# Loads issued in pieces between the first gathers, one-hots kept in PSUM, and narrower target windows for part of the sorted edges

### Which function is being tuned?

```python
dst = jnp.minimum((6250 * jax.random.uniform(key, (200000,)) ** 2.0).astype(jnp.int32), 49999)
_o = jnp.argsort(dst, stable=True); src = src[_o]; dst = dst[_o]
...
# layer 0: per edge, rows of x at src, times the 4 attributes of the edge, summed by dst, small products, relu
ss, vv = (s[src], v[src])
m = jnp.concatenate([out0, out1.reshape(-1, 3 * MUL1)], axis=1)   # linear in ss, vv and sh
m_agg = jax.ops.segment_sum(m, dst, num_segments=n)
...
# layer 1: rows of the first layer's result at src, times weights made from edge_attr_10, summed by dst
h = jax.nn.relu(edge_length_embedded @ W_fc1 * (1.0 / np.sqrt(N_BASIS))) * RELU_GAIN
w = h @ W_fc2 * (1.0 / np.sqrt(N_RADIAL))
m0 = w0 * y0 * e0; m1 = (w1 * y0)[:, :, None] * e1[:, None, :]; ...
s0 = jax.ops.segment_sum(m0, edge_dst, num_segments=N) * inv; ...
```

### What was edited?

Three things. The large loads at the beginning are cut into pieces and issued inside the loop, each after the rows of a certain block have landed (`after_rows`). The unscaled one-hot of a block is written to the block's own PSUM bank behind its sums, and the counts it is compared with lie in PSUM too; SBUF keeps only the four scaled ones. And a block's window is 16 targets wide up to block 260 of the 522 and 24 up to block 384 in the first layer, 16 in the first 40 of 87 iterations in the second layer, and 32 elsewhere; targets outside a narrower window are marked as outside 32.

```diff
+NARROW, MIDDLE = (16, 260), (24, 384)
+FIRST_W = NARROW[0]
...
-        hot = [carve(K * 5 * W).rearrange("p (k j n) -> p k j n", k=K, j=5) for _ in range(2)]
+        hot = [carve(K * 4 * W) for _ in range(2)]
...
+        counts = [banks[s][:, (5 + K) * W:(6 + K) * W] for s in range(2)]
+        def hots(s, w):
+            return hot[s][:, 0:K * 4 * w].rearrange("p (k j n) -> p k j n", k=K, j=4)
+        def onehot(s, w):
+            return banks[s][:, 5 * W:5 * W + K * w].rearrange("p (k n) -> p k n", k=K)
+        def width(b):
+            return next((w for w, until in (NARROW, MIDDLE) if b + HB < until), W)
...
-            body(0, True, False, None)
+            body(0, True, False, None, FIRST_W, FIRST_W)
             with engine.Fori(1, EARLY) as i:
-                body(i, False, False, None)
+                body(i, False, False, None, FIRST_W, FIRST_W)
             before_flags()
             found = found or load_flags(engine)
             _, late, in_order = found
             with engine.If(in_order):
-                body(EARLY, False, False, 0)
+                body(EARLY, False, False, 0, W, FIRST_W)
                 with engine.Fori(EARLY + 1, ITERS - 1) as i:
-                    body(i, False, False, i - EARLY)
-                body(ITERS - 1, False, True, NE - 1)
+                    body(i, False, False, i - EARLY, W, W)
+                body(ITERS - 1, False, True, NE - 1, W, W)
...
-        def onehots(dve, dst, t):
-
-            return dve.tensor_tensor(dst[:, :, 0, :], iota[:].rearrange("p (o n) -> p o n", o=1).to_broadcast([P, K, W]),
-                                     rel[:, bass.ds(t, K)].rearrange("p (k o) -> p k o", o=1).to_broadcast([P, K, W]), ALU.is_equal)
-
-        def scaled_onehots(dve, dst, t, built, c):
+        def attr(t, w):
+            return sh[:, bass.ds(t, K), :].rearrange("p k (j o) -> p k j o", o=1).to_broadcast([P, K, 4, w])
+        def onehots(dve, s, t, w):
+            return dve.tensor_tensor(onehot(s, w), counts[s][:, 0:w].rearrange("p (o n) -> p o n", o=1).to_broadcast([P, K, w]),
+                                     rel[:, bass.ds(t, K)].rearrange("p (k o) -> p k o", o=1).to_broadcast([P, K, w]), ALU.is_equal)
+        def scaled_onehots(dve, s, t, built, c, w):
             dve.wait_ge(built, c + 1)
-            return dve.tensor_tensor(dst[:, :, 1:5, :], dst[:, :, 0:1, :].to_broadcast([P, K, 4, W]), attr(t), ALU.mult)
+            return dve.tensor_tensor(hots(s, w), onehot(s, w).rearrange("p k (j n) -> p k j n", j=1).to_broadcast([P, K, 4, w]), attr(t, w), ALU.mult)
...
+        def sum_bank(s, w):
+            return banks[s][:, 0:4 * w], banks[s][:, 4 * w:5 * w]
+        def add_sums(dve, c, bank, base, summed, added, w):
             dve.wait_ge(summed, c)
             if not early(c, 2):
                 dve.wait_ge(added, c - 1)
-            dst = acc[:, :, bass.ds(base, W)]
-            dve.tensor_tensor(dst, dst, bank[:, 0:5 * W].rearrange("p (j n) -> p j n", j=5), ALU.add).then_inc(added, 1)
+            dst = acc[:, :, bass.ds(base, w)]
+            dve.tensor_tensor(dst, dst, bank[:, 0:5 * w].rearrange("p (j n) -> p j n", j=5), ALU.add).then_inc(added, 1)
...
+        REL_CUTS = (SOON, (SOON + TILES) // 2, TILES)
+        SH_AT = (9, 11, 13, 15, 17)
+        SH_CUTS = [SOON + n * (TILES - SOON) // len(SH_AT) for n in range(len(SH_AT))] + [TILES]
...
-                sp.dma_start(dst_rows.bitcast(I32), a["dst"].rearrange("(p b e) -> p b e", p=ITERS, b=U)).then_inc(dst_loaded, 16)
-                sp.dma_start(dst_front.bitcast(I32), a["dst"][0:HT * P].rearrange("(p k e) -> p k e", p=HB, k=K)).then_inc(dst_loaded, 16)
-                sp.dma_start(rel[:, 0:HT].bitcast(I32), a["dst_tiles"][:, 0:HT]).then_inc(rel_loaded, 16)
-                sp.dma_start(rel[:, SOON:].bitcast(I32), a["dst_tiles"][:, SOON:]).then_inc(rel_loaded, 16)
+                sp.wait_ge(soon_loaded, 32)
+                sp.dma_start(dst_front.bitcast(I32), a["dst"][0:HT * P].rearrange("(p k e) -> p k e", p=HB, k=K)).then_inc(dst_front_loaded, 16)
+                sp.dma_start(rel[:, 0:HT].bitcast(I32), a["dst_tiles"][:, 0:HT]).then_inc(rel_front_loaded, 16)
+                sp.wait_ge(mins_front_found, 1)
+                sp.dma_start(mins_dram.rearrange("(p k) -> p k", p=HB), tile_mins).then_inc(mins_front_stored, 16)
+                sp.wait_ge(mins_front_stored, 16)
+                sp.dma_start(mins_b, mins_dram.rearrange("(o t) -> o t", o=1).to_broadcast([P, HT])).then_inc(mins_front_loaded, 16)
+                sp.dma_start(src_t.rearrange("p (g t) -> p g t", t=H), a["src"][0:LIST0].rearrange("g p t -> p g t")).then_inc(src_front_loaded, 16)
+                def after_rows(b):
+                    sp.wait_ge(gathered[0][b % U], b // U * (16 * K) + 16 * K)
...
-                sp.wait_ge(bases_found, 1)
-                sp.dma_start(base_dram.rearrange("(p b) -> p b", p=ITERS), bmin_i).then_inc(bases_stored, 16)
-                sp.wait_ge(bases_stored, 16)
-                sp.dma_start(base_b, base_dram.rearrange("(o b) -> o b", o=1).to_broadcast([P, BLOCKS])).then_inc(bases_loaded, 16)
-                sp.dma_start(base_row, base_dram.rearrange("(o b) -> o b", o=1)).then_inc(bases_loaded, 16)
-
-                sp.wait_ge(mins_front_found, 1)
-                sp.dma_start(mins_dram.rearrange("(p k) -> p k", p=HB), tile_mins).then_inc(mins_front_stored, 16)
-                sp.dma_start(sh[:, SOON:], a["sh"][:, SOON:]).then_inc(sh_rest_loaded, 16)
-                sp.dma_start(sh[:, 0:HT], a["sh"][:, 0:HT]).then_inc(sh_rest_loaded, 16)
-                sp.dma_start(src_t.rearrange("p (g t) -> p g t", t=H), a["src"][0:LIST0].rearrange("g p t -> p g t")).then_inc(src_front_loaded, 16)
-                sp.wait_ge(mins_front_stored, 16)
-                sp.dma_start(mins_b, mins_dram.rearrange("(o t) -> o t", o=1).to_broadcast([P, HT])).then_inc(mins_front_loaded, 16)
-                radial_in(0)
...
+                def load_dst(n):
+                    lo, hi = n * (ITERS // 2), (ITERS // 2, ITERS)[n]
+                    sp.dma_start(dst_rows[lo:hi].bitcast(I32), a["dst"][lo * U * BE:hi * U * BE].rearrange("(p b e) -> p b e", p=hi - lo, b=U))\
+                      .then_inc(dst_loaded, 16)
+                def load_rel(n):
+                    lo, hi = REL_CUTS[n:n + 2]
+                    sp.dma_start(rel[:, lo:hi].bitcast(I32), a["dst_tiles"][:, lo:hi]).then_inc(rel_loaded, 16)
+                def load_sh(n):
+                    lo, hi = SH_CUTS[n:n + 2]
+                    sp.dma_start(sh[:, lo:hi], a["sh"][:, lo:hi]).then_inc(sh_rest_loaded, 16)
+                def bases_out():
+                    sp.wait_ge(bases_found, 1)
+                    sp.dma_start(base_dram.rearrange("(p b) -> p b", p=ITERS), bmin_i).then_inc(bases_stored, 16)
+                    sp.wait_ge(bases_stored, 16)
+                    sp.dma_start(base_row, base_dram.rearrange("(o b) -> o b", o=1)).then_inc(bases_loaded, 16)
+                    sp.dma_start(base_b, base_dram.rearrange("(o b) -> o b", o=1).to_broadcast([P, BLOCKS])).then_inc(bases_loaded, 16)
...
+                    if b in (1, 2):
+                        after_rows(b)
+                        load_dst(b - 1)
+                    if b == 3:
+                        after_rows(b)
+                        sp.dma_start(sh[:, 0:HT], a["sh"][:, 0:HT]).then_inc(sh_front_loaded, 16)
+                    if b in (4, 6):
+                        after_rows(b)
+                        load_rel(b // 2 - 2)
+                    if b == 8:
+                        bases_out()
+                    if b in SH_AT:
+                        after_rows(b)
+                        load_sh(SH_AT.index(b))
+                    if b == 12:
+                        radial_in(0)
...
+                act.wait_ge(bases_found, 1)
...
+                    relative(0, HB, base_b)
+                    relative(HB + SHORT, BLOCKS, base_b)
+                    dve.drain()
+                    for lo, hi, w in ((0, NARROW[1] * K, NARROW[0]), (NARROW[1] * K, MIDDLE[1] * K, MIDDLE[0])):
+                        dve.tensor_scalar(outside[:, lo:hi], rel[:, lo:hi], float(w), float(W - w), ALU.is_ge, ALU.mult)
+                    dve.drain()
+                    dve.tensor_tensor(rel[:, 0:MIDDLE[1] * K], rel[:, 0:MIDDLE[1] * K], outside, ALU.add)
+                    dve.drain().then_inc(rel_all_found, 1)
...
-                        dve.wait_ge(acc_zeroed, 2)
+                        dve.wait_ge(acc_zeroed, 4)
                     if b == HEAVY_AT - 1:
                         dve.wait_ge(acc_zeroed, 6)
+                    if b == SHORT - 1:
+                        dve.wait_ge(sh_rest_loaded, 16 * len(SH_AT))
...
+                        find_mins()
+                    if b == 1:
                         find_limits()
-                    if b == 3:
+                    if b == 4:
                         find_bases()
-                    if b == 4:
```

(91 more changed lines are left out.)

2 lines of the change are left out of this document (removed).

### What does the profiler show before the change?

One profiled execution on the slowest core, in us unless ns is written; L12 is line 12 of the kernel. 1 busy time (PEld: TensorE's weight loads), 2 busy tenths in 40 slices (PEclk: granted clock), 3 DMA queues, 4 the chain that ended last, 5 costly groups with the idle time before them and its releaser, 6 DMA issues.

```text
span 3673.2 us, 103762 instructions
## 1 busy us (share of the span) xinstructions
PE 3284.9 (89%) x36530; PEld 2887.7 (79%) x36530; DVE 2154.3 (59%) x5634; ACT 1360.2 (37%) x3786; POOL 2730.3 (74%) x2840
## 2 busy tenths in 40 slices
PE   3888999999999977778999999999999999999998
PEld 3877889888888866657777777777888888888887
DVE  4444455566666644445666666666666666666665
ACT  3777788866666532211111111111222222222222
POOL 4777777777777777776777777777777777777775
PEclk7899999999999986778999999999999999999998
DMA  4333444445555543332333333333333333333332
GB/s 105 79 80 80 122 105 122 119 118 133 137 135 131 145 116 91 96 93 67 78 78 78 77 78 78 78 78 77 82 86 86 85 85 85 84 85 85 85 85 66
DMA packets 384095, 346.68 MB, mean 94 GB/s; under 512 B 156396, under 2 KB 338041, under 8 KB 383642
## 3 DMA queue, kind: packets, MB, share of 16 engines
q0 software_dynamic: 135648, 231.69, 26.4%
q1 hardware_dynamic: 245617, 111.47, 12.3%
q10 hardware_dynamic: 2592, 0.36, 0.1%
HBM read 319.14 MB, written 24.07 MB: 93 GB/s over the span
## 4 chain that ended last, share of the span: by engine, by line
POOL 47%; issue 26%; PE 17%; DMA 4%; DVE 2%; ACT 2%; POOLq 1%; DVEq 0%; SPq 0%; ACTq 0%
POOL work L333 47%; PE psum_all L387 4%; PE psum_all L1219 3%; PE psum_all L1238 3%; PE psum_all L391 2%; PE psum_all L1225 2%; DMA work<-in_x,idx 2%; DMA work<-y_dram,idx 2%; PE psum_all L516 1%; ACT acc L290 1%; ACT work L1088 1%; PE psum_all L398 1%; PE psum_all L535 1%; DVE work L377 0%; PE psum_all L394 0%
## 5 line engine op out<-in xcount | busy, mean ns | idle before, releaser
L333 POOL DMA_INDIRECT work<-y_dram,idx x1566 | 1497.8, 956 | 486.1 <-issue 445.3
L333 POOL DMA_INDIRECT work<-in_x,idx x1260 | 1227.5, 974 | 420.7 <-issue 365.7
L387 PE MATMUL psum_all<-work 128*128 128x128 f32 x5652 | 883.8, 295 | 355.0 <-DMA work<-in_x,idx 160.3
L387 PEld LDWEIGHTS psum_all<-work 128*128 128x128 f32 x5652 | 760.2, 201 | 502.3 <-issue 183.7
L1171 ACT ACTIVATE work<-psum_all 100x384 f32<-100x384 f32 x522 | 255.1, 489 | 1295.7 <-PE psum_all L1288 1200.5
L411 DVE TENSOR_TENSOR acc<-acc,psum_all 128x160 f32 x942 | 414.7, 440 | 527.9 <-PE psum_all L391 395.4
L1308 PE MATMUL psum_all<-fc,work 100*128 100x192 f32 x3132 | 652.8, 345 | 0.0
L373 DVE TENSOR_TENSOR work<-psum_all,work 128x384 f32<-128x384 f32 x522 | 291.2, 558 | 587.6 <-DMA work<-y_dram,idx 570.5
L347 DVE TENSOR_TENSOR work<-work,sh 128x384 f32<-128x384 f32 x942 | 526.9, 559 | 84.9
L1308 PEld LDWEIGHTS psum_all<-fc,work 100*128 100x128 f32 x3132 | 497.9, 190 | 91.3 <-issue 91.2
L1088 ACT ACTIVATE work<-work,sh 128x128 f32<-128x128 f32 x1224 | 388.9, 388 | 174.2 <-PE psum_all L1225 171.2
(11 more groups left out here) (135 smaller groups left out, 2577.8 us busy)
## 6 DMA issues: line engine op xcount, KB each, us to landing
work<-in_x SPq DMA_DIRECT2D x120, 320.0 KB
work<-y_dram,idx POOLq DMA_INDIRECT x1566
work<-in_x,idx POOLq DMA_INDIRECT x1260
rad_dram<-work SPq DMA_DIRECT2D x261, 45.0 KB
work<-rad_dram SPq DMA_DIRECT2D x522, 22.5 KB
work<-rad_dram SPq DMA_DIRECT2D x522, 15.0 KB
work<-rad_dram SPq DMA_DIRECT2D x522, 7.5 KB
work<-in_radial SPq DMA_DIRECT2D x87, 90.0 KB
```

The source lines that it names most:

```text
L333: pool.indirect_dma_start(gat[q][:, k, :], None, table, bass.IndirectOffsetOnAxis(idx[h][:, t:t + 1], 0)).then_inc(landed[q], 16)
L387: pe.matmul(bank[0].rearrange("p (j n) -> p j n", j=4), rows[:, k, 0:P], hots[:, k, 1:5, :], start=(k == 0), stop=(k == K - 1))
```

### What were the times without the change?

| what | value |
|---|---|
| time, median of 3 runs | 3669.2 us (3666.69 to 3676.46) |
| profiled execution | 3674.96 us, its span 3673.2 us |
| PE busy | 3284.9 us (89%) |
| GpSimd (POOL) busy | 2730.3 us (74%) |
| VectorE (DVE) busy | 2154.3 us (59%) |
| ScalarE (ACT) busy | 1360.2 us (37%) |
| mean granted TensorE clock | 0.954 |
| chain that ended last, by engine | POOL 47%, issue 26%, PE 17%, DMA 4% |

### What did the forecast say?

The prediction took GpSimd's gather issue rate as the bound, not TensorE. From 3669 us it took 27 gained on the index wait and added 1 lost to DMA sharing: 3643 us, range 3628 to 3662 us.

### What happened to the run time?

Slower: a run takes 12.1% more time than it did.

The changed kernel took 4112.7 us (median, 4109.6 to 4120.4) against 3669.9 us for the kernel before, a ratio of 1.1207 (95% interval 1.1184 to 1.123). It is 12% slower, where 3643 us had been forecast.

What follows compares the result with a forecast made beforehand.

Steps and rivals of the forecast that it cites:

- The step that failed: Narrower windows, both layers: matmul columns and VectorE time saved come off engines with slack, 0 us; a lower TensorE clock does no harm.
- The way to the other side: Both layers: TensorE's clock falls to half, GpSimd waits 0.1 us a block over 522 blocks, 52 us; about 3695 us, slower 0.06.
- The index wait: Beginning: GpSimd's 32.5 us wait for its index list shrinks to 5 us as loads in pieces let the reload pass, 27 us gained.
- sharing the DMA engines: Loads issued inside the loop: the same bytes now share the DMA engines with the gathers, 1 us lost.
- The one-hots in PSUM: Unscaled one-hots placed in PSUM: counted as 0 us.
- GpSimd's issue of gathers sets the pace: Whole kernel: bound by GpSimd's gather issue, 2826 gathers at 1.255 us, about 3547 of 3673 us, not by TensorE.
- VectorE's added work at the beginning: Second pass over rel and later tables: costs none, since six buffers lie between VectorE and GpSimd.

### Why was the prediction wrong?

**The main cause, which the prediction priced at nothing: narrow windows cost TensorE its clock.** In the second layer's first 240 blocks, 16 targets wide, the granted clock is 0.50 instead of 1.00, and a block takes 5.82 us of TensorE instead of the 3.77 us in which GpSimd issues its three gathers. The second layer grew from 2001.2 to 2470.5 us. With that width alone put back to 32 the kernel took 3617.8 us, where the kernel before took 3658.3 on the same chip. With that width alone changed in the kernel before it took 4140.6 us there. With two useless matmul products added to each narrow block, the clock rose to 1.00 and the kernel took 3656.9 us instead of 4112.7 (about 12 us of the difference is the chip): more work for TensorE made it some 440 us faster, which a theory of too much work cannot give.

**The step that failed** was: columns come off an engine with slack, so they count 0 us; the clock may fall, but from 1620 to 1640 us it was 0.66 and 17 gathers still passed. That window was the wrong witness. It lies before the second layer's first gather at 1672.0 us, in the last blocks of the first layer, which have no edge-weight products. Two lines of the kernel before in that window, at the low clock (start, us, what, idle before):

```profile
1625.99 1.62 PE L387 MATMUL psum_all<-work 128*128 128x128 f32 x6 [0.49 <-DMA work<-in_x,idx]
1627.54 0.93 PE L391 MATMUL psum_all<-work 128*32 128x32 f32 x24
```

They are the sums of one block, some 2.5 us, which fits into 3.77 us at either clock. A narrow block of the second layer, with its edge weights, took 5.82 us at the low clock, for an estimated 3.2 at full (from the run with extra products), 1.8 times as long, and does not fit. The window was also only 20 us long, at a mean of both levels, with six buffers between GpSimd and TensorE. When the second layer was run with 60 blocks 32 wide and then 180 blocks 16 wide, the clock fell to 0.50 at the passage, and the gathers kept their pace for about 30 us too, before they went down to eleven in 20 us. What had to be asked was whether a block of the second layer fits at the lower level for good. The rows of before gave reason to ask: 3.53 us of TensorE in a block of 3.77 us at full clock leave 6% of room.

**The way to the other side was named, and priced nine times too low.** The prediction spoke of the clock falling to half, at 0.1 us a block over all 522 blocks, 52 us against 27 gained, with a chance of 6% for slower. It was 2.05 us a block over 240 blocks, 469 us in the second layer. In the first layer the fall did not come: there the clock was 0.97 from 500 to 1000 us, before and after. The 0.1 us came from no row. The three edge-weight products alone, which were not narrowed, take 2.22 us in a block at half clock and 1.17 in a block at full clock, both in the changed kernel's chain of waits: over 1 us a block.

**What is known of the low clock, and what is open.** At full clock a narrow block would need an estimated 3.2 us of TensorE against GpSimd's 3.77, so TensorE would pause. With 60 blocks 32 wide and then 180 16 wide, the clock fell from 1.00 while TensorE was busy 8.4 of 10 us. At 0.50 it no longer pauses: in the changed kernel it is busy 1390 of 1390 us (1650 to 3040 us), and still the clock stays down. It rises when 32-wide blocks come, at about 3044 us. "TensorE: Matmul & The Clock Gate" of the Trainium skill says in "What's actually happening" that "the default state is throttled, and activity releases the throttle", by how busy the array has been. With activity read as the profile's busy time the trace disagrees: 100% busy for 1390 us did not release it, and the run with two more products a block was 100% busy too and had 1.00. Why the clock stays down under narrow blocks remains open: which of their matmuls matters was not taken apart.

**The index wait.** The prediction said: 27 us gained of GpSimd's 32.5 us wait for its index list, 1 lost to sharing the DMA engines. The wait did get shorter, but the term was mis-sized: 21.8 us of waiting are left, not 5, so 10.7 are gained. The loads in pieces alone made the kernel 11 us faster (3647.4 against 3658.8 us), and the gathers of the first layer took 970 ns with them instead of 974, so no loss to sharing shows in these. The changed kernel's timeline, SyncE's issues, and VectorE and GpSimd when they go on (start, us, what, idle before and its releaser), and two windows (length, busy us of PE, PE's weight loads, VectorE, ScalarE and GpSimd, clock, DMA share, GB/s):

```profile
21.74 4.85 SPq L894 DMA_DIRECT2D acc<-in_dst  x2
...
26.71 1.64 SPq L339 DMA_DIRECT2D idx<-in_src  x1
...
47.11 2.55 DVE L1421 TENSOR_REDUCE work<-acc 87x6 f32<-87x2304 int32 x1 [21.64 <-DMA acc<-in_dst]
47.54 0.95 POOL L350 DMA_INDIRECT work<-in_x,idx  x1 [21.83 <-DMA idx<-in_src]
...
30.00:40.00 10.00, 0.00 (x0) 0.00 (x0) 0.00 (x0) 0.00 (x0) 0.00 (x0) 1.00 0.41 111
40.00:50.00 10.00, 0.00 (x0) 0.00 (x0) 2.85 (x3) 0.00 (x0) 1.90 (x2) 1.00 0.09 32
```

The two pieces of `dst` go ahead of the list on SyncE's queue, the list is issued at 26.71 us, and GpSimd, which waits for it, goes on at 47.54, just after VectorE is let go by those pieces. From 30 to 40 us the DMA engines are 41% busy and from 40 to 50 us 9%, so they had room; that the list waits for its turn behind these transfers is argued from the order, and moving it ahead of them was not tried.

**The one-hots in PSUM, counted as 0, gave 29 us.** With the loads kept and all windows wide, the kernel took 3618.1 us with them in PSUM and 3647.4 us with them in SBUF. The gathers of the first layer took 951 instead of 970 ns and those of the second 945 instead of 954, which over 1260 and 1566 gathers is 24.2 and 13.1 us less busy time. The prediction looked for their worth on VectorE, whose scaled one-hots took 558 and 559 ns, and not on the engine that sets the pace. "SBUF — State Buffer" of the Trainium skill says, in "Who interferes with whom", that a VectorE instruction with two SBUF inputs contends with a GpSimd instruction that reads SBUF, and one with at most one such input does not. The two runs agree with it in direction: with the one-hots and the counts in PSUM, the comparison that builds them and the scaling have one SBUF input each instead of two, and a gather is 9 to 19 ns shorter on the mean. It is not shown that the inputs are the cause: the comparison also writes to PSUM instead of SBUF, and the two were not separated.

**What held.** With the second layer 32 wide throughout, the clock there is 1.00 and GpSimd's issue of gathers sets the pace, 320 gathers in 400 us. In the first layer, narrow windows bring nothing: with them narrow the kernel took 3617.8 us and with them wide 3618.1. VectorE's added work at the beginning does not stand among GpSimd's waits.

### What carries over to other kernels?

Before work is taken off an engine that is nearly full but not the bound, ask what its clock does: price the stage with TensorE at half its clock, and if it doesn't fit there, the work saved is a risk and not a free gift. Read the granted clock beside the busy share; 100% busy at 0.50 looks like a stage with too much work for TensorE, and here it was cured by giving it more to do or by leaving the windows wide. And where GpSimd's gathers set the pace, look at what VectorE keeps in SBUF beside them: moving the unscaled one-hots and the counts into PSUM was worth 0.8% here, without taking an instruction out of a block.

### What did the runs show of the hardware?

- TensorE stayed at a granted clock of 0.50 for 1390 us (1650 to 3040 us) while the profile had it busy all the time, and rose to 1.00 within 10 us of wider matmuls (0.50 from 3030 to 3040 us, 1.00 from 3050 to 3060 us). A clock of 1.00 also fell under the narrow blocks (from 1860 us on, in the run with 60 blocks 32 wide and then 180 blocks 16 wide).
- 480 useless products in 240 blocks raised the clock from 0.50 to 1.00 and turned a stage of 5.8 us a block into one of 3.87 us.
- A gather on GpSimd was 9 to 19 ns longer on the mean (954 and 970 instead of 945 and 951 ns) with the unscaled one-hots and the counts of VectorE's `tensor_tensor` instructions in SBUF than with both in PSUM.
- A 4.5 KB index list issued at 26.7 us let GpSimd go on at 47.5 us, behind two transfers of some 390 KB each, while the DMA engines were 41% busy (30 to 40 us) and then 9% (40 to 50 us).
